# Feed-forward loop of a cross-attention and FFN kernel laid out anew over three pairs, with two sets of scratch in DRAM and the residual added on GpSimd

**Profiler page.** The page is one execution under the profiler, slowest core; times in us unless marked ns, Lnnn a source line. Parts: engine busy times, 40 slices in busy tenths (PEclk is TensorE's granted clock), DMA queues, the critical chain, the costliest instruction groups (busy, mean ns, idle before and its releaser), DMA issues.

```text
span 484.1 us, 23947 instructions
## 1 busy us (share of the span) xinstructions
PE 394.1 (81%) x10155; PEld 332.6 (69%) x10155; DVE 358.1 (74%) x808; ACT 283.1 (58%) x419; POOL 133.4 (28%) x142
## 2 busy tenths in 40 slices
PE   1877989999999985575988888798888888888855
PEld 1656779888888873364766776676676667766754
DVE  6797779988989825478488769767876976787632
ACT  3585778887887645143555655465455546545523
POOL 7645788898998630000000000000000000000000
PEclk9999999999999997589899999999999999999989
DMA  7962995464530000436446445553644565365540
GB/s 182 365 211 84 327 318 182 156 222 142 191 134 0 1 4 1 107 107 196 113 111 202 111 123 185 147 162 114 202 126 125 169 160 154 109 202 129 144 150 11
DMA packets 63036, 71.16 MB, mean 147 GB/s; under 512 B 41112, under 2 KB 52120, under 8 KB 63000
## 3 DMA queue, kind: packets, MB, share of 16 engines
q1 hardware_dynamic: 63000, 70.66, 48.3%
HBM read 62.52 MB, written 8.12 MB: 146 GB/s over the span
## 4 chain that ended last, share of the span: by engine, by line
PE 40%; DVE 16%; DMA 15%; ACT 12%; issue 9%; SPq 1%; POOL 0%; DVEq 0%; ACTq 0%; POOLq 0%
DMA pj_dram<-ctxf_all 8%; PE ps L1123 5%; DMA ctxf_all<-pj_dram 4%; PE ps L1315 3%; PE ps L1371 3%; ACT pf L586 3%; DMA dv_dram<-mixs 3%; PE ps L1360 3%; PE ps L1322 2%; PE ps L1156 2%; PE ps L1292 2%; PE ps L1170 2%; DVE ah L1051 2%; PE ps L1171 2%; PE ps L1172 2%
## 5 line engine op out<-in xcount | busy, mean ns | idle before, releaser
L1030 DVE TENSOR_TENSOR attnf<-ps,rinv 128x512 f32<-128x512 f32 x32 | 20.6, 686 | 58.7 <-PE ps L1360 55.7
L471 POOL TENSOR_TENSOR nat<-ctxf_all,nat 128x640 f16<-128x640 f32 x32 | 54.8, 1714 | 25.1 <-ACT nat L575 25.1
L1123 PE MATMUL ps<-ident,nat 128*128 128x128 f16 x768 | 57.4, 224 | 5.0 <-DVE ctxT L804 2.6
L477 POOL TENSOR_TENSOR p<-pf,p 128x672 f16<-128x672 f32 x32 | 55.3, 1727 | 18.7 <-ACT p L589 18.7
L1292 PE MATMUL ps<-xn,mT 128*128 128x112 f16 x256 | 40.9, 216 | 16.0 <-issue 12.6
L1123 PEld LDWEIGHTS ps<-ident,nat 128*128 128x128 f16 x768 | 45.7, 100 | 7.7 <-issue 6.1
L575 ACT CAST nat<-ctxf_all 128x1536 f16<-128x1536 f32 x32 | 47.5, 1483 | 5.2 <-DMA ctxf_all<-in_ctx_dram 2.9
L1315 PE MATMUL ps<-ctxf_all 128*64 128x56 f16 x1536 | 29.9, 199 | 19.7 <-DMA ctxf_all<-pj_dram 16.0
L804 DVE COPY ctxT<-ps 128x1024 f16<-128x1024 f16 x64 | 42.4, 682 | 2.7 <-PE ps L1123 2.7
L1315 PEld LDWEIGHTS ps<-ctxf_all 128*64 128x64 f16 x1536 | 28.2, 119 | 22.2 <-issue 22.2
L1294 PE MATMUL ps<-xn,mT 128*128 128x112 f16 x256 | 40.8, 215 | 0.0
(11 more groups left out here) (169 smaller groups left out, 1183.7 us busy)
## 6 DMA issues: line engine op xcount, KB each, us to landing
ctxf_all<-in_ctx_dram SPq DMA_DIRECT2D x32, 704.0 KB
ctxf_all<-dv_dram SPq DMA_DIRECT2D x16, 952.0 KB, 5.1
ctxf_all<-dm_dram SPq DMA_DIRECT2D x16, 896.0 KB, 4.6
ctxf_all<-pj_dram SPq DMA_DIRECT2D x16, 256.0 KB, 2.7
pj_dram<-ctxf_all SPq DMA_DIRECT2D x16, 224.0 KB, 5.5
ctxf_all<-in_ctx_dram SPq DMA_DIRECT2D x32, 46.0 KB
dm_dram<-chosen_o SPq DMA_DIRECT2D x64, 7.0 KB
x_all<-in_x_dram SPq DMA_DIRECT2D x4, 224.0 KB
```

The lines of the kernel that those rows point to most:

```text
L471: pool.tensor_tensor(nat[k][:, 1, 7 * C:], ctxf[k][:, 7 * C:], nat[k][:, 0, 7 * C:], ALU.subtract).then_inc(natlo2, 1)
L477: pool.tensor_tensor(p16[:, 1, :, b, 0:S], pf[b][:, :, :], p16[:, 0, :, b, 0:S], ALU.subtract).then_inc(plo, 1)
L1123: last = pe.transpose(ps[:, (3 * b + c) % 2, :].bitcast(F16)[:, P * (j % 8):P * (j % 8) + P], nat[k][:, j // TK, C * (j % TK):C * (j % TK) ...
```

**Old kernel.**

| what | value |
|---|---|
| time, median of 3 | 486.43 us (484.88 to 490.49) |
| profiled execution: its own time, its span | 485.87 us, 484.1 us |
| busy share of the span | PE 81%, VectorE 74%, ScalarE 58%, GpSimd 28% |
| mean granted TensorE clock | 0.972 |
| DMA queue of the transfers, share of 16 engines | 48.3% |
| read from and written to HBM | 62.52 MB, 8.12 MB |
| read back per pair | mixes 952 KB, masks 896 KB, projections 256 KB |

**Task.**

```python
def _L0_ffn_ref(x, Wq, Wk, Wv, Ws, Wd, Wo):
    H, DH, E, K = (16, 64, 8, 2)
    scale = DH ** (-0.5)
    q = jnp.einsum('btc,hdc->bhtd', x, Wq)
    k = jnp.einsum('btc,hdc->bhtd', x, Wk)
    gate_v = jnp.einsum('btc,hec->bthe', x, Ws)
    w, sel = jax.lax.top_k(gate_v, K)
    wsig = jax.nn.sigmoid(w)
    oh = jax.nn.one_hot(sel, E, dtype=x.dtype)
    mix_v = jnp.einsum('bthk,bthke->bthe', wsig, oh)
    proj_v = jnp.einsum('btc,edc->bted', x, Wv)
    v = jnp.einsum('bthe,bted->bhtd', mix_v, proj_v)
    scores = jnp.einsum('bhid,bhjd->bhij', q * scale, k)
    probs = jax.nn.softmax(scores, axis=-1)
    attn = jnp.einsum('bhij,bhjd->bihd', probs, v)
    gate_o = jnp.einsum('btc,hec->bthe', x, Wd)
    _, sel_o = jax.lax.top_k(gate_o, K)
    mask_o = jax.nn.one_hot(sel_o, E, dtype=x.dtype).sum(axis=3)
    res = jnp.einsum('bthe,bthd,efd->bthf', mask_o, attn, Wo)
    return res.sum(axis=2)
x = x + _L0_xattn_ref(_layernorm(x), ctx, ctx, Wq, bq, Wk, bk, Wv, bv)
x = x + _L0_ffn_ref(_layernorm(x), Wq, Wk, Wv, Ws, Wd, Wo)
```

**Modification.** The loop runs from -2 to 16. In iteration i, TensorE turns the exponentials of pair i, makes the key products and scores of pair i + 1, the masked results and the output of pair i - 1, the values and the attention of pair i, and the gates and projections of pair i + 2; the other engines are reordered to match. The scratch in DRAM exists twice, for even and odd pairs, and both sets are zeroed at the start; all writes of a pair are now issued ahead of its reads. ScalarE forms the mix weights from the tanh (VectorE did), VectorE writes the split mixes in two operations instead of four, and the identity product is gone: ScalarE copies the output, and GpSimd adds x to it in a loop of its own. Functions whose bodies are as before under a new name, and what is removed, are mostly left out of the diff.

```diff
-        dv_dram = nc.dram_tensor("dv_dram", (P, VROW), F16).ap()
-        dm_dram = nc.dram_tensor("dm_dram", (P, OROW), F16).ap()
-        pj_dram = nc.dram_tensor("pj_dram", (P, JROW), F16).ap()
+        dv_dram = [nc.dram_tensor(f"dv_dram{k}", (P, VROW), F16).ap() for k in range(2)]
+        dm_dram = [nc.dram_tensor(f"dm_dram{k}", (P, OROW), F16).ap() for k in range(2)]
+        pj_dram = [nc.dram_tensor(f"pj_dram{k}", (P, JROW), F16).ap() for k in range(2)]
...
+        mixs = sb("mixs", [P, E, 2, H], F16)
+        up_col = sb("up_col", [P, 1])
...
-            for rows, n in ((dv_dram, VROW), (dm_dram, OROW), (pj_dram, JROW)):
+            scratch = [(rows[k], n) for k in range(2) for rows, n in ((dv_dram, VROW), (dm_dram, OROW), (pj_dram, JROW))]
+            for rows, n in scratch:
...
+            def mixes_out(pair):
+
+                after(sp, f_mix, pair + 1)
+                after(sp, d_dv, 16 * (pair - 1))
+                sp.dma_start(mix_blocks(pair), mixs[0:NT, :, :, :].rearrange("t e s h -> t e (s h)")).then_inc(d_mixw, 16)
+
+            def projections_out(pair):
+
+                after(sp, f_pje, pair + 1)
+                after(sp, f_pjl, pair + 1)
+                after(sp, d_pj, 16 * (pair - 1))
+                sp.dma_start(projected_blocks(pair), pjn[0:NT, :, :, :].rearrange("t e s d -> t e (s d)")).then_inc(d_pjw, 16)
+
+            def masks_out(pair):
+
+                after(sp, f_mo, pair + 1)
+                after(sp, d_dm, 16 * (pair - 1))
...
+            def mixes_in(pair):
+
+                sp.wait_ge(d_mixw, 16 * pair + 16)
+                after(sp, f_vt, pair)
+                sp.dma_start(dv_row, dv_dram[pair % 2][:, :]).then_inc(d_dv, 16)
+
+            def projections_in(pair):
+
+                sp.wait_ge(d_pjw, 16 * pair + 16)
+                after(sp, f_vt, pair)
+                sp.dma_start(pj_row, pj_dram[pair % 2][:, :]).then_inc(d_pj, 16)
+
+            def masks_in(pair):
+
+                sp.wait_ge(d_dmw, 64 * pair + 64)
+                after(sp, f_a, pair)
+                sp.dma_start(dm_row, dm_dram[pair % 2][:, :]).then_inc(d_dm, 16)
...
+            for i in range(-1, NP + 1):
+                if has(i):
+                    masks_in(i)
+                if has(i + 1):
+                    mixes_out(i + 1)
+                    projections_out(i + 1)
+                    masks_out(i + 1)
+                    mixes_in(i + 1)
+                    projections_in(i + 1)
+                if has(i - 1):
+                    result_out(i - 1)
             sp.wait_ge(d_out, 32 * NP)
 
...
+            with pool.Fori(0, NP) as i:
+                after(pool, f_yc, i + 1)
+                pool.tensor_tensor(y_all[:, bass.ds(i * C, C)], y_all[:, bass.ds(i * C, C)], x_all[:, bass.ds(i * C, C)],
+                                   ALU.add).then_inc(f_y, 1)
...
+            def turned_exps(pair):
+
+                after(act, f_et, pair + 1)
+                after(act, f_pv, pair)
+                act.copy(eT[:, :, :].rearrange("p (a k) n -> p a (k n)", a=2), ps[:, 0:2, :]).then_inc(f_ete, 1)
...
+            def mix_weights(pair):
+
+                after(act, f_th, pair + 1)
+                after(act, f_mix, pair)
+                act.activation(thp[0:NT, :, :], th[0:NT, :, :], ACT.Identity, bias=up_col[0:NT, 0:1], scale=0.5 * MIX_UP).then_inc(f_thp, 1)
...
+            def output(pair):
+
+                after(act, f_o, pair + 1)
+                act.copy(y_all[:, bass.ds(pair * C, C)], ps[:, 3, 0:C]).then_inc(f_yc, 1)
...
+            def high_results(pair):
+
+                after(act, f_a, pair)
+                for b in range(2):
+                    k = slice(K16 * b, K16 * b + K16)
+                    after(act, f_nrm, 2 * pair + 1 + b)
+                    act.copy(ah[:, k, 0, :], attnf[:, k, :]).then_inc(f_ahi, 1)
...
+            def iteration(i):
+                if has(i):
+                    turned_exps(i)
+                if has(i + 1):
+                    key_products(i + 1)
+                    high_projections(i + 1)
+                    mix_weights(i + 1)
+                if has(i + 2):
+                    normalise(i + 2)
+                if has(i - 1):
+                    turned_result(i - 1)
+                if has(i):
+                    turned_values(i)
+                    values_out(i)
+                if has(i + 2):
+                    xnT_evac(i + 2)
+                if has(i + 1):
+                    exponentials(i + 1)
+                if has(i - 1):
+                    output(i - 1)
+                if has(i + 2):
+                    gates_out(i + 2)
+                if has(i):
+                    high_results(i)
+                if has(i + 2):
+                    half_turns(i + 2)
+
...
             def mixing(i):
 
-                after(dve, f_th, i + 1)
-                dve.tensor_scalar(thp[0:NT, :, :], th[0:NT, :, :], 1.0, 0.5 * MIX_UP, ALU.add, ALU.mult).then_inc(f_thp, 1)
-                dve.wait_ge(f_thp, i + 1)
+                after(dve, f_thp, i + 1)
                 dve.wait_ge(f_mv, i + 1)
                 dve.tensor_tensor(mix[0:NT, :, :], thp[0:NT, :, :], chosen[0:NT, :, :], ALU.mult).then_inc(f_mxx, 1)
-                by_parity = lambda t: t[0:NT, :, :].rearrange("p (k a) e -> p a k e", a=2)
                 after(dve, d_mixw, 16 * i)
-                for a in range(2):
-                    dve.tensor_tensor(mixs[0:NT, :, 0, a, :].rearrange("p e k -> p k e"), by_parity(thp)[:, a, :, :],
-                                      by_parity(chosen)[:, a, :, :], ALU.mult).then_inc(f_mxx, 1)
-                dve.wait_ge(f_mxx, 3 * i + 3)
-                for a in range(2):
-                    last = dve.tensor_tensor(mixs[0:NT, :, 1, a, :].rearrange("p e k -> p k e"), by_parity(mix)[:, a, :, :],
-                                             mixs[0:NT, :, 0, a, :].rearrange("p e k -> p k e"), ALU.subtract)
-                last.then_inc(f_mix, 1)
+                dve.tensor_tensor(mixs[0:NT, :, 0, :].rearrange("p e h -> p h e"), thp[0:NT, :, :], chosen[0:NT, :, :], ALU.mult).then_inc(f_mxx, 1)
+                dve.wait_ge(f_mxx, 2 * i + 2)
+                dve.tensor_tensor(mixs[0:NT, :, 1, :].rearrange("p e h -> p h e"), mix[0:NT, :, :],
+                                  mixs[0:NT, :, 0, :].rearrange("p e h -> p h e"), ALU.subtract).then_inc(f_mix, 1)
...
+            def low_projections(i):
+
+                after(dve, f_pje, i + 1)
+                dve.tensor_tensor(pjn[0:NT, :, 1, :], ps[0:NT, 5, :].rearrange("p (e d) -> p e d", d=DH), pjn[0:NT, :, 0, :],
+                                  ALU.subtract).then_inc(f_pjl, 1)
...
+            def shares(i):
+
+                after(dve, f_rs, i + 1)
+                dve.reciprocal(rinv[:, :], rs[:, :]).then_inc(f_ri, 1)
+                after(dve, f_ri, i + 1)
+                after(dve, f_pv, i + 1)
+                after(dve, f_ahi, 2 * i)
+                for b in range(2):
+                    k = slice(K16 * b, K16 * b + K16)
+                    dve.tensor_tensor(attnf[:, k, :], ps[:, 6 + b, :].rearrange("p (k d) -> p k d", d=DH),
+                                      rinv[:, :].rearrange("p (k b) -> p b k", b=2)[:, b, :].unsqueeze(2).broadcast_to((P, K16, DH)),
+                                      ALU.mult).then_inc(f_nrm, 1)
+
+            def low_results(i):
+
+                after(dve, f_a, i)
+                for b in range(2):
+                    k = slice(K16 * b, K16 * b + K16)
+                    after(dve, f_nrm, 2 * i + 1 + b)
+                    after(dve, f_ahi, 2 * i + 1 + b)
+                    dve.tensor_tensor(ah[:, k, 1, :], attnf[:, k, :], ah[:, k, 0, :], ALU.subtract).then_inc(f_alo, 1)
+
+            def iteration(i):
+                if has(i - 1):
+                    low_results(i - 1)
+                if has(i + 1):
                     top_two(i + 1)
                     second(i + 1)
-
-            dve.wait_ge(c_zero, 21)
+                    mixing(i + 1)
+                    low_projections(i + 1)
+                    differences(i + 1)
+                if has(i):
+                    row_sums(i)
+                if has(i + 2):
+                    low_tokens(i + 2)
+                if has(i):
...
+            def key_products(pair):
+
+                after(pe, f_xnTe, pair + 1)
+                after(pe, f_xh, pair + 1)
+                after(pe, f_xl, pair + 1)
+                after(pe, f_yc, pair - 2)
+                z_heads(0, 2).then_inc(f_z1, 1)
+                after(pe, f_ete, pair)
+                z_heads(8, 0).then_inc(f_z2, 1)
+            def masked_results(pair):
+
+                after(pe, d_dm, 16 * (pair + 1))
+                after(pe, f_vve, pair + 1)
+                after(pe, f_ge, upto(pair + 3))
+                for q in range(NQ):
...
+            def mixed_values(pair):
+
+                after(pe, d_dv, 16 * (pair + 1))
+                after(pe, d_pj, 16 * (pair + 1))
```

(223 more changed lines are left out.)

182 lines of the change are left out of this document (20 added, 162 removed).

**Forecast.** It took a ring spanning two pairs, through DRAM, as the limit. Steps of 15.2 us make fourteen pairs 213 us instead of 239, gaining 26; the start gives perhaps 6, costs about 1: 455 us, between 441 and 475.

**Effect.** The kernel now needs 8.0% less time.

The kernel after the change takes 447.14 us (median of 4 runs, 446.54 to 452.39), against 486.69 us before: 0.920 of it, with a 95% interval of 0.911 to 0.929. The profiled execution has a span of 444.8 us, 39.3 us less than the 484.1 us before.

What follows compares the result with a forecast made beforehand.

Steps and rivals of the forecast that it cites:

- a ring over two pairs: Feed-forward loop: mixing, projections' write, read back and the product waiting for them set the time, 17.07 us a pair.
- VectorE's stops of 3 us a pair at the attended product: Feed-forward loop: VectorE also waits for the attended results, 15.3 us in five pairs; the new order shrinks that stop.
- 15.2 us foretold: New feed-forward loop: length of one step, against 17.07 us a pair before.
- TensorE was put at 13.9 us a step: New loop: TensorE's work per pair, 14.3 us before, 13.9 us left without the identity product.
- VectorE was put at 12.9: New loop: VectorE's work per pair, 13.1 us before, about 12.9 us after, plus gaps.
- the allowance for waits and gaps: New loop: neither engine hidden perfectly, with waits on low projections, ScalarE's copies and low results; step taken as 15.2 us.
- 26 us foretold: Feed-forward loop: fourteen pairs take 213 us instead of 239, a gain of 26 us.
- A gain of 6 us at the start: Start of the loop: feeding the first scratch earlier gives perhaps 6 us.
- 1 us for GpSimd's addition and the doubled zeroing together: Outside the steady loop: GpSimd's addition and zeroing both scratch sets cost about 1 us.
- 0.4 us a pair foretold: TensorE's output product: dropping the identity product saves 1.9 us in five pairs, 0.4 us a pair.
- The rival: Loop's DRAM queue: reads and earlier writes crowd it, mixed products wait, step 17.5 us, kernel 492 us; slower given 0.06.
- some 11 us between the end of mixing and its reader: New loop: some 11 us for a way through DRAM of about 10.6 us, so little exposed.

**Why the prediction was right in its direction, and where it was off.**

**The main cause.** VectorE no longer stands still in each step of the feed-forward loop. In the old order TensorE could make the second half of its key products only after VectorE's low projections (what is left of the projections when their f16 copy is taken off), and the attended product only after that; the next thing in VectorE's order was the attended product, and it waited 3.06 us for it. In the new order, with PSUM places to match, the scores come ahead of the attended product, and VectorE takes their differences, the row sums and the low tokens in that time; 0.63 us of the wait is left. Over twelve steady steps VectorE's waits fell from 39.4 to 9.5 us with its busy time nearly as before (155.5 and 154.2 us), and the steps became 31.3 us shorter, 14.29 us each instead of 16.90.

Four other parts of the change were undone one at a time in the new kernel, and none brought the time near the 487 us of before: with one set of scratch it took 444.2 us, with the identity product on TensorE again 446.9 us, with the mix weights on VectorE again 446.1 us, with the transfers in their old order 452.0 us. And the transfers' new order alone, in the old loop, gave 485.0 us. The split mixes, written in two operations instead of four, were not undone; the traces give them 1.50 us in either kernel (351.78 to 353.28 before, 312.65 to 314.15 after). Which of the moves inside the order counts most was not tried, nor what a single one, the low projections ahead of the mixing, would do in the old loop.

**What set the time before.** The prediction said that a ring over two pairs set it: mixing, the projections' write, their read back, and the product that waits for them. This step missed. That way is on the profile's chain, from the product at 330.64 us to the one at 363.86, 33.2 us for two steps, but it was not what held the loop. With the projections written ahead of the large read the transfers left the chain entirely, and the old loop still took 16.83 us a step and the kernel only 0.3% less. The 11.1 us that TensorE had waited for DRAM in twelve steps came back as a longer wait, 17.6 us instead of 6.5, for VectorE's low projections. The ring that set the step held VectorE's whole order and the two products of TensorE between its low projections and the attended product; it came round every 16.85 us before and every 16.84 us with the writes first. The prediction did name VectorE's stops of 3 us a pair at the attended product, which are the idle part of this ring, but as an addition and not as the limit. It foretold that the new order would shrink them, which is why the forecast of a large gain still held; that the way through DRAM, which it took for the limit, was worth next to nothing in the old loop makes this in part luck.

**The step after: 15.2 us foretold, 14.29 measured.** The engines' work was sized well. TensorE was put at 13.9 us a step and has 13.2 (158.86 us busy in the twelve steps); VectorE was put at 12.9 and has 12.9 (154.21). What was too large was the allowance for waits and gaps: 2.3 us of VectorE's step (15.2 less 12.9) against 1.4 measured. The waits that were named, for the low projections, ScalarE's copies and the low results, are just those of the ring that now sets the step, but they are short: about 0.9 us of TensorE's a step at the low projections and 0.63 us of VectorE's at the attended product. Moving the low projections ahead of the mixing took the step to 13.52 us and the kernel to 436.8 us, which shows that this ring, and not the work of an engine, bounded the 14.29.

**The gain over fourteen pairs: 26 us foretold, 37.3 measured.** Twelve steady steps gave 31.3 us (2.61 each). The other 6 us are the first and the last of the fourteen, 17.1 and 19.1 us before, 14.2 and 16.0 after; the forecast took one length for all.

**The start and the costs.** A gain of 6 us at the start was foretold, and 1 us for GpSimd's addition and the doubled zeroing together. The second stage did reach its second pair's mixed values 6.6 us sooner, counted from the end of the first stage, but the first stage ended 3.0 us later (its last head products start at 184.90 us instead of 181.89). The zeroing of the second set fell into the stretch from 60 to 80 us in which the context streams in: DMA 95% busy instead of 79%, TensorE 15.8 us busy instead of 18.5. With one set that stretch had 17.4 us, the head products started at 183.19 us, and the kernel took 444.2 us. So 1 us was too little. By these starts the zeroing accounts for 1.7 of the 3.0 us, but single profiles scatter by more than the rest: in five profiles with two sets the head products started between 183.38 and 188.02 us, in three with one set between 181.89 and 183.19. By the times, which do not overlap (446.54 to 452.39 us with two sets, 443.54 to 444.72 with one), the second set cost about 3 us. The tail cost another 1.6 us, of which GpSimd's addition is 0.45; there the granted clock was lower, 0.77 in the last 18.8 us against 0.90 before in the last 17.

**The identity product: 0.4 us a pair foretold, nothing measured.** It was counted from TensorE's busy time. With it back the step was 14.28 us and the kernel took 446.9 us: it runs while ScalarE copies the values, and TensorE has to wait for that copy in any case (2.9 us in thirteen steps without the product, nothing with it).

**The rival**, that the queue is crowded and each step grows to 17.5 us, did not come. The prediction counted some 11 us between the end of mixing and its reader, and there were 10.7 (299.87 to 310.61 us); the projections landed at about 308.6 us (read issued at 303.53, with the median of 5.1 us to landing), some 2 us ahead. With the old order of the transfers this margin was gone, and TensorE waited at the mixed values in ten steps, 6.7 us in all, though the steady step stayed at 14.29 us.

**What to carry to other kernels.**

A transfer that stands in the chain of waits is worth only what lies between its ring and the next one: here 15% of the whole chain was transfers, and taking them off it brought 0.3%. The wait moved and did not go: 11.1 us less at the product that reads from DRAM, 11.1 us more at the key products. Before pricing such a fix, follow one step of the loop through the engines' own orders and add up the other ring. The sign of it was an engine off the chain that stopped for the same 3 us in every step. The Trainium skill, page "Perfetto Trace Analysis", section "Optimization Strategy", says to find the gaps on the engine that matters and what blocks it there; this case agrees, and shows that a ring with short gaps (0.9 and 0.63 us in 14.28) can still be cut by moving one operation that another engine waits for ahead of work that nobody waits for so soon.

**What the runs showed of the hardware.**

A short VectorE operation behind another one of its engine was nearly free: an operation of 0.22 us made the stretch around it 0.07 us longer, since it began 0.13 us after the start of the one before and filled a gap of waits. And 2.15 MB more written (10.27 instead of 8.12) went with about 2.7 us less work of every engine in a stretch where the DMA engines had been 79% busy and now were 95%; with the second set left out TensorE did 1.65 us more in that stretch, and the kernel took about 3 us less.
